# Expert lists read once into SBUF, weights loaded expert by expert

### What does this kernel compute?

```python
h = feats * rsqrt(deg_out)[:, None]
m = segment_sum(h[src], dst) * rsqrt(deg_in)[:, None]
x = m @ W_gc + b_gc + feats @ W_res + b_res
vals, idx = top_k(x @ Wg + bg, 2)
gates = softmax(vals)
# each expert e works on the nodes that picked it, at most CAP = 1024 of them
h1 = gelu(h @ w1[e] + b1[e])
h2 = h1 @ w2[e] + b2[e]
y = x + sum_over_the_2_picks(gate * h2)
z = batchnorm(y) * gamma + beta        # over the nodes
out = layernorm(feats + z)
```

### What was edited?

`lists` loses its padding and is laid out so that one contiguous load brings all 512 tiles' lists (64 experts of 8) into SBUF, as `lists_s`. VectorE copies the list of each tile from there into a ring `kept` with an operation of its own, for tile t + 5 after the result of tile t - 1, and gathers and scatters read `kept`. `place` computes the new slot with three more small operations on VectorE, two of them with a drain. The weights are loaded by a loop over the experts: those of experts 0 and 1 behind the last block's sums, those of 2 to 7 when the second gather has landed, those of expert e when the last tile of expert e - 8 has its result; `w_landed` counts the experts that are in. One piece of x follows each group of eight experts. `b1` is turned earlier, and the engines read one packed word for a tile.

```diff
-    LROWS = CAP + P
-    NSLOT = NEXP * LROWS
+    TPE = CAP // P
+    NSLOT = NEXP * CAP
...
+        LT = FB + RING * (HK + 1) * D
+        lists_s = big[:, LT:LT + NSLOT // P * 4].bitcast(I32).rearrange("p (r c) -> p r c", c=4)
...
-        list_in = [sem(f"list_in{s}") for s in range(RING)]
+        list_in, lists_kept, w_landed = sem("list_in"), sem("lists_kept"), sem("w_landed")
...
+
+            def load_weights(e, s):
+
+                sp.dma_start(w1s[:, s, :, :], w1[ds(e, 1), :, :].rearrange("e (k p) h -> p (e k) h", p=P)).then_inc(w_in[s], 16)
+                sp.dma_start(w2s[:, s, :, :], w2[ds(e, 1), :, :].rearrange("e (k p) d -> p (e k) d", p=P)).then_inc(w_in[s], 16)
+                sp.dma_start(b2s[:, s, :], b2[ds(e, 1), :].to_broadcast([P, D])).then_inc(w_in[s], 16)
+
+            sp.wait_ge(summed, NB + 2)
             for s in range(2):
-                sp.wait_ge(x_out[s], x_out_total(s))
-
-            sp.wait_ge(tiles_ready, 1)
+                load_weights(s, s)
             for s in range(2):
                 sp.wait_ge(list_out[s], 16 * list_out_total(s))
+            sp.dma_start(lists_s[:, :, :].rearrange("p r c -> p (r c)"), lists.rearrange("(p r) c -> p (r c)", p=P)).then_inc(list_in, 16)
+            for s in range(2):
+                sp.wait_ge(w_in[s], 48)
+                sp.sem_inc(w_landed, 1)
+            sp.wait_ge(tiles_ready, 1)
             last = sp.value_load(last_i[0:1, 0:1], min_val=1, max_val=TMAX)
-            with sp.Fori(0, TLOOP // RING) as i:
-                with sp.If(i * RING < last + 1):
-                    for s in range(RING):
-                        t = i * RING + s
-                        with sp.If(t < last + 1):
-                            code = sp.value_load(tile_i[0:1, 0, ds(t, 1)], min_val=0, max_val=(8 * NEXP * RING) - 1)
-                            e = sp.snap((code >> CE) & (NEXP - 1))
-                            j = sp.snap((code >> CJ) & (CAP // P - 1))
-                            ws = sp.snap(code & (RING - 1))
-                            sent, used, at = sp.to_reg(i * 16 + 16), sp.to_reg(t + 1), sp.snap(e * LROWS + j * P)
-                            sp.wait_ge(tiles_ready, 1)
-                            sp.wait_ge(y_out[s], sent)
-                            sp.wait_ge(tile_done, used)
-                            sp.dma_start(lt[:, s, :], lists[ds(at, P), :]).then_inc(list_in[s], 16)
-                            with sp.If(j == 0):
-                                sp.dma_start(w1s[:, ds(ws, 1), :, :].rearrange("p s k h -> p (s k) h"),
-                                             w1[ds(e, 1), :, :].rearrange("e (k p) h -> p (e k) h", p=P)).then_inc(w_in[s], 16)
-                                sp.dma_start(w2s[:, ds(ws, 1), :, :].rearrange("p s k d -> p (s k) d"),
-                                             w2[ds(e, 1), :, :].rearrange("e (k p) d -> p (e k) d", p=P)).then_inc(w_in[s], 16)
-                                sp.dma_start(b2s[:, ds(ws, 1), :].rearrange("p s d -> p (s d)"),
-                                             b2[ds(e, 1), :].to_broadcast([P, D])).then_inc(w_in[s], 16)
-                            with sp.Else():
-                                sp.sem_inc(w_in[s], 48)
-
-                for h, pieces in enumerate((range(0, NPC // 2), range(NPC // 2, NPC))):
-                    with sp.If(i == h + 1):
-                        for j in pieces:
-                            sp.dma_start(F[:, j * BLK7:(j + 1) * BLK7, :], blocks(xtab, j * BLK7, BLK7)).then_inc(x_in, 16)
+            sp.wait_ge(xg_in[1], 16)
+            for s in range(2, RING):
+                load_weights(s, s)
+                if s < 2 + RING // 4:
+                    continue
+                sp.wait_ge(w_in[s - RING // 4], 48)
+                sp.sem_inc(w_landed, 1)
+            with sp.Fori(1, NEXP // RING) as i:
+                for s in range(RING):
+                    e = i * RING + s
+                    freed = sp.value_load(ends_i[0:1, ds(e - RING, 1)], min_val=2, max_val=2 + TMAX)
+                    landed = sp.to_reg((i + (0 if s < 2 else 1)) * 48)
+                    sp.wait_ge(tiles_ready, 1)
+                    sp.wait_ge(y_ready, freed)
+                    load_weights(e, s)
+                    sp.wait_ge(tiles_ready, 1)
+                    sp.wait_ge(w_in[(s - 2) % RING], landed)
+                    sp.sem_inc(w_landed, 1)
+                sp.dma_start(F[:, ds((i - 1) * BLK7, BLK7), :], xtab[ds((i - 1) * (BLK7 * P), BLK7 * P), :].rearrange("(b p) d -> p b d", p=P)).then_inc(x_in, 16)
+            for s in range(RING - 2, RING):
+                sp.wait_ge(w_in[s], NEXP // RING * 48)
+                sp.sem_inc(w_landed, 1)
...
-            def fetch(t, i, s):
+            def fetch(t, s):
                 with pool.If(t < last + 1):
-                    listed, turned = pool.to_reg(i * 16 + 16), pool.to_reg(t + 1)
+                    turned = pool.to_reg(t + 1)
                     pool.wait_ge(tiles_ready, 1)
-                    pool.wait_ge(list_in[s % RING], listed)
+                    pool.wait_ge(lists_kept, turned)
                     pool.wait_ge(tx_done, turned)
-                    pool.indirect_dma_start(xg[:, s % RING, :], None, xtab, bass.IndirectOffsetOnAxis(ap=lt[:, s % RING, 0:1], axis=0)
+                    pool.indirect_dma_start(xg[:, s % RING, :], None, xtab, bass.IndirectOffsetOnAxis(ap=kept[:, s % RING, 0:1], axis=0)
                                             ).then_inc(xg_in[s % RING], 16)
...
+            act.wait_ge(built, NB * BPB + OHB)
+            act.dma_start(b1_s, b1).then_inc(b1_in, 16)
             turn_x(NPAIR - 1, 2)
             gate_exp(NPAIR - 1, (NPAIR - 1) % 2, 2)
+            act.wait_ge(b1_turned, 1)
+            nc.scalar.copy(b1T[:, :, :], bank[0][:, 0:HK * NEXP].rearrange("p (k e) -> p k e", k=HK)).then_inc(b1_ready, 1)
...
-            act.dma_start(b1_s, b1).then_inc(b1_in, 16)
-            act.wait_ge(b1_turned, 1)
-            nc.scalar.copy(b1T[:, :, :], bank[7][:, 0:HK * NEXP].rearrange("p (k e) -> p k e", k=HK)).then_inc(b1_ready, 1)
...
-            def layer1(t, i, s):
-                pe.wait_ge(w_in[s % RING], i * 48 + 48)
+            def slot_before(t):
+
+                return pe.snap(pe.value_load(tile_i[0:1, 0, ds(t, 1)], min_val=0, max_val=((XMAX + 1) << 2 * EB) - 1) & (RING - 1))
+
+            def layer1(t, s):
                 pe.wait_ge(w1_ready, t + 1)
                 pe.wait_ge(h1_ready, t * HK + HK)
                 pe.wait_ge(tiles_ready, 1)
...
-                dve.scalar_tensor_tensor(slot_f[:, 0:nb], expert[:, s, 0:nb], float(LROWS), rank[:, 0:nb], ALU.mult, ALU.add)
+                dve.tensor_copy(rank_i[:, 0:nb], rank[:, 0:nb])
+                dve.scalar_tensor_tensor(slot_f[:, 0:nb], expert[:, s, 0:nb], TPE * P / NSLOT, rank[:, 0:nb], ALU.mult, ALU.add)
+                dve.drain()
+                dve.tensor_scalar(deep[:, 0:nb], rank_i[:, 0:nb], P.bit_length() - 1, None, ALU.logical_shift_right)
                 dve.wait_ge(egap_ready, j + 1)
                 dve.tensor_scalar(gap[:, s, 0:nb], egap[:, s, 0:nb], 1.0, None, ALU.add)
                 dve.drain()
+                dve.scalar_tensor_tensor(over[:, 0:nb], deep[:, 0:nb], float(1 - NSLOT), over[:, 0:nb], ALU.mult, ALU.add)
+                dve.drain()
                 if not isinstance(j, int) or j >= 2:
                     dve.wait_ge(list_out[s], list_before(j, s))
-                dve.tensor_tensor(slot[:, s, 0:nb], slot_f[:, 0:nb], over[:, 0:nb], ALU.add)
+                dve.scalar_tensor_tensor(slot[:, s, 0:nb], slot_f[:, 0:nb], float(NSLOT // P), over[:, 0:nb], ALU.mult, ALU.add)
...
-            def stage_w1(t, i, s):
-
-                ws = dve.snap(dve.value_load(tile_i[0:1, 1, ds(t, 1)], min_val=0, max_val=RING * RING - 1) & (RING - 1))
-                dve.wait_ge(w_in[s % RING], i * 48 + 48)
+            def keep_list(x, i, s):
+
+                dve.wait_ge(y_out[s], i * 16 + 16)
+                dve.tensor_scalar(kept[:, s, :], lists_s[:, ds(x, 1), 0:3].rearrange("p r c -> p (r c)"), 0, None, ALU.logical_shift_right
+                                  ).then_inc(lists_kept, 1)
+
+            def stage_w1(t, s, e):
+
+                ws = dve.snap(e & (RING - 1))
+                landed = dve.to_reg(e + 1)
+                dve.wait_ge(tiles_ready, 1)
+                dve.wait_ge(w_landed, landed)
                 dve.wait_ge(h_done, t + 1)
                 dve.tensor_copy(w1c[s % 2], w1s[:, ds(ws, 1), :, :].rearrange("p s k h -> p (s k) h")).then_inc(w1_ready, 1)
 
-            def result(t, i, s):
-                code = dve.value_load(tile_i[0:1, 0, ds(t, 1)], min_val=0, max_val=(8 * NEXP * RING) - 1)
-                ws = dve.snap(code & (RING - 1))
-                dve.wait_ge(y_out[s], i * 16 + 16)
+            def result(t, s, ws):
                 dve.wait_ge(tile_done, t + (RING + 1))
```

(117 more changed lines are left out.)

4 lines of the change are left out of this document (removed).

### Where does the old version spend its time?

One profiled execution on the slowest core, in us unless ns is written; L12 is line 12 of the kernel. 1 busy time (PEld: TensorE's weight loads), 2 busy tenths in 40 slices (PEclk: granted clock), 3 DMA queues, 4 the chain that ended last, 5 costly groups with the idle time before them and its releaser, 6 DMA issues.

```text
span 1673.1 us, 43698 instructions
## 1 busy us (share of the span) xinstructions
PE 1498.6 (90%) x11629; PEld 1254.0 (75%) x11630; DVE 1072.7 (64%) x2372; ACT 695.5 (42%) x1579; POOL 484.8 (29%) x442
## 2 busy tenths in 40 slices
PE   4989959999999999999999993988999999999342
PEld 3777747888888888888888883877888888888342
DVE  7988897787877777878878753333333333333685
ACT  1548565343444444443434431333333333333247
POOL 5458200121121121111211204434454545554000
PEclk9999978999999999999999996999999999999675
DMA  9122110101101101110110204686766666765854
GB/s 303 60 70 78 42 36 14 39 14 50 38 13 50 38 29 34 38 50 13 38 50 13 69 15 140 210 275 194 228 218 208 197 205 213 220 195 164 304 163 154
DMA packets 163903, 187.47 MB, mean 112 GB/s; under 512 B 34052, under 2 KB 132135, under 8 KB 163698
## 3 DMA queue, kind: packets, MB, share of 16 engines
q1 hardware_dynamic: 143842, 149.93, 27.9%
q0 software_dynamic: 18144, 35.99, 7.0%
q10 hardware_dynamic: 1872, 1.02, 0.2%
HBM read 140.63 MB, written 51.34 MB: 115 GB/s over the span
## 4 chain that ended last, share of the span: by engine, by line
PE 77%; DVE 6%; POOL 4%; DMA 4%; issue 3%; ACT 3%; SPq 2%; DVEq 1%; ACTq 0%; POOLq 0%
PE banks L1016 34%; PE banks L1135 13%; PE banks L1126 12%; PE banks L1004 9%; PE banks L922 2%; POOL work L567 2%; POOL work L563 2%; PE banks L1108 2%; PE banks L1035 1%; PE banks L903 1%; ACT big L860 1%; DVE work L1231 1%; DMA lt<-lists 1%; DMA work<-ytab 1%; DMA work<-xtab,lt 1%
## 5 line engine op out<-in xcount | busy, mean ns | idle before, releaser
L1016 PE MATMUL banks<-parts_r,counts_r 128*128 128x512 f32 x2401 | 604.6, 401 | 1.0 <-issue 1.0
L1016 PEld LDWEIGHTS banks<-parts_r,counts_r 128*128 128x128 f32 x2401 | 438.8, 189 | 87.6 <-issue 1.2
L754 ACT CAST counts_r<-banks 128x784 fp32r<-128x784 f32 x392 | 300.1, 817 | 428.8 <-PE banks L1004 414.3
L1231 DVE TENSOR_TENSOR work<-edge,iota_two 128x1024 bf16<-128x1024 bf16 (+1 forms) x784 | 433.0, 622 | 47.1 <-PE banks L1004 38.2
L589 POOL DMA_INDIRECT lists<-entry,slot x98 | 120.8, 1232 | 714.7 <-DVEq L1478 640.9
L1126 PE MATMUL banks<-work 128*128 128x128 f32 x1984 | 248.1, 279 | 1.4
L1135 PE MATMUL banks<-big,work 128*128 x992 | 246.0, 391 | 0.7 <-ACT work L821 0.4
L1126 PEld LDWEIGHTS banks<-work 128*128 128x128 f32 x1984 | 235.8, 195 | 5.3 <-issue 5.2
L1135 PEld LDWEIGHTS banks<-big,work 128*128 128x128 f32 x992 | 179.4, 191 | 36.9 <-issue 9.3
L1004 PEld LDWEIGHTS banks<-work 128*128 128x128 bf16 x3136 | 152.9, 99 | 72.1 <-issue 67.6
L1004 PE MATMUL banks<-work 128*128 128x98 bf16 x3136 | 185.1, 210 | 17.1 <-DVE work L1231 9.0
(11 more groups left out here) (210 smaller groups left out, 1124.5 us busy)
## 6 DMA issues: line engine op xcount, KB each, us to landing
work<-in_L_gnn_w_dram SPq DMA_DIRECT2D x64, 512.0 KB
big<-in_L_gnn_w_dram SPq DMA_DIRECT2D x64, 512.0 KB
ytab<-zeros SPq DMA_DIRECT2D x11, 1024.0 KB
big<-in_L_gnn_b_dram SPq DMA_DIRECT2D x64, 128.0 KB
restab<-big SPq DMA_DIRECT2D x7, 896.0 KB, 4.1
big<-xtab SPq DMA_DIRECT2D x7, 896.0 KB, 11.9
res_mem<-restab SPq DMA_DIRECT2D x24, 256.0 KB, 2.8
xtab<-pair_mem SPq DMA_DIRECT2D x24, 256.0 KB, 2.2
```

Source lines behind the costliest of these rows:

```text
L754: nc.scalar.copy(counts[h][:, :, i * WB * WN:(i + 1) * WB * WN].rearrange("p b (h w) -> p h b w", h=2), built_ps[i % 2][:, :, 0:WB * WV // ...
L1016: last = pe.matmul(agg_ps[h], counts[h][:, b, :], parts[:, b, :], start=(b == 0), stop=(b == NB - 1))
L1231: return dve.tensor_tensor(hot, digits.rearrange("p (c t) -> p c t", t=2).unsqueeze(2).to_broadcast([P, c, n, 2]), iota_two[:, 0:n, :].uns ...
```

### How fast was the old version?

| what | value |
|---|---|
| time, median of 3 (lowest to highest) | 1673.73 us (1672.33 to 1673.73) |
| the profiled execution: its own time, its span | 1674.93 us, 1673.1 us |
| busy share of the span: TensorE, VectorE, ScalarE, GpSimd | 90%, 64%, 42%, 29% |
| 1180 to 1500 us, the undisturbed expert stage | 160 turning matmuls, two for a tile, so 80 tiles in 320 us: 4.0 us a tile |
| the same, 1180 to 1240 us | TensorE busy 59.55 of 60 us, granted clock 1.00, DMA 219 GB/s |
| 1060 to 1100 us | TensorE busy 34.64 of 40 us, DMA 262 GB/s |
| 1100 to 1140 us | TensorE busy 34.83 of 40 us, granted clock 0.92 |
| 400 to 980 us: idle of TensorE's weight loads put down to VectorE's one-hots (L1231) | 2.9 us |
| lists: issue of the first load, issue of the first gather | 1021.87 us, 1024.30 us |
| scatters to `ytab`: the one issued at 1072.72 us | landed after 5.11 us |
| last scatter to `ytab` issued; first load of `ytab` issued | 1552.28 us, 1555.19 us |

### What was expected?

The prediction took TensorE, busy for 99% of a 4.0 us tile, to bound the expert stage. It summed 4 (start) + 14 (stalls) - 2 (costs) = 16 us gained, or 1657.5 us, range 1651 to 1667 us.

### Did it help?

Faster: a run takes 1.8% less time than it did.

| | before | after |
|---|---|---|
| time, median of 8 runs each | 1674.05 us (1672.06 to 1675.36) | 1643.61 us (1641.19 to 1646.47) |
| ratio of the times, 95% interval | | 0.9819 (0.9809 to 0.983) |
| the profiled execution's span | 1673.1 us | 1641.5 us |
| first turned tile | 1028.75 us | 1028.68 us |
| first to last turned tile (124 steps) | 515.25 us | 483.62 us |

The kernel is 30.4 us faster, against 16 us forecast and a range that ended at 1651 us. The span of the profiled execution is 31.6 us shorter, and all of it lies in the expert stage, between its first and its last turned tile (a turned tile is one whose 128 rows TensorE has transposed; ScalarE copies it to SBUF as xT, the first layer's input).

What follows compares the result with a forecast made beforehand.

Steps and rivals of the forecast that it cites:

- the start: Start of the expert stage: loading all lists at once lets the first gather start about 1 us later, net 4 us less.
- the stalls: Two places in the expert stage where a list waits behind queued pieces of x: 8.3 and 6 us, all 14 gained.
- The step that failed: Undisturbed expert stage: the change shortens no matmuls, so gain comes only where the stage leaves its 4.0 us a tile.
- TensorE busy for 99%: Undisturbed part of the expert stage: a tile takes 4.0 us, TensorE is busy for 99% of it and bounds the kernel.
- its next tile is slow too: First stall of the expert stage: TensorE stands still and the following tile is slow, 16.35 us for two tiles, 8.3 too many.
- The costs: About 0.6 us more VectorE work for each pair of blocks, charged 1 us, and 1 us on the last two placements.
- The way to a slower kernel: VectorE waits for an earlier scatter before each list copy; at 8.5 us, 0.5 us a tile, 1718 us; chance of slower 0.07.

### Why was the prediction wrong?

The direction was right, and so were two terms of the sum, the start and the stalls, but the gain of 30.4 us was nearly double the 16 us forecast, and 1643.6 us lies below the range of 1651 to 1667 us. In the traces the gain of the expert stage is made up of three parts: 15.0 us from two stalls that are gone, 4.2 us from a quicker start, and 12.4 us from the pace of the undisturbed tiles, which the forecast had put at nothing.

**The step that failed** is this one: "Nothing in the change shortens those matmuls, so the gain can only come from the places where the stage leaves this pace." The matmuls did not get shorter, but the pace of 4.0 us a tile was not TensorE's own. A tile went through a closed loop: turned tile, copy of xT, read of the expert's number on ScalarE, first gelu, TensorE's wait for it, three register operations, second layer. The second layer's eight matmuls took 1.95 us where the same eight took 1.73 us at the head of every eighth tile. The change moves ScalarE's read ahead of the copy and takes one register operation from TensorE's sequencer. In the kernel after, the sequencer is past the wait at 1332.13 us, 0.72 us before the second layer's first weight load; in the kernel before it was 0.30 us.

Four runs bear this out. In the kernel before, moving the read alone took the time from 1675.1 to 1654.8 us. In the changed kernel, putting the read back cost 4.2 us, putting the register operation back nothing, and both together 8.8 us: the two cover for each other, so neither can be priced alone. Between 3 and 5 us of the 12.4 stay open: by the times 8.8 us came back with both, by the traces 7.5 us in the same 119 steps. TensorE's sequencer also lost one wait in each tile, that for the weights; putting it back wasn't tried.

The 12.4 us are a difference of two terms, and the forecast had neither. One pass of the loop body, eight tiles, took 32.1 us before, 30.2 us with only the read moved, and 31.2 us with the whole change. So over the 119 undisturbed steps the loop was worth some 29 us, and something in the rest of the change gave back some 15 us of them; both are estimates from these passes. For the new work in each tile the forecast had charged nothing.

The forecast took "TensorE busy for 99%" for "TensorE at its limit". The Trainium skill, in "Perfetto Trace Analysis", section "Identifying the Most-Contended Engine", says that the busy share of matmuls is no good measure of how near TensorE is to its limit, since pipelined instructions look smaller. By that rule the 99% proved nothing, and the trace agrees: from 1180 to 1300 us TensorE was busy for 99.3% of the time before and 98.9% after, with 777 matmuls recorded before and 800 after: as busy, with 3% more done.

**The start** was forecast as 4 us gained, since one load brings all lists instead of one for each tile, and gave 4.2. The one load took 4.77 us (estimate 5). The first gather started 1.5 us later (1 us in the forecast), but landed in 2.8 us instead of 4.4, so that nothing was lost at the first tile; the second was turned 1.90 us behind it instead of 6.13.

**The stalls**, two places where TensorE waits for a gather whose list is late behind pieces of x, were forecast as 14 us and gave 15.0. (The pieces of x came as three and then four in the kernel before; the text ahead of the prediction and the prediction have it the other way round, which changes no number.) The reason was right too: a list of one tile stood behind the pieces of x on the sync engine's queue. With the lists in SBUF but the bursts put back the time was 1643.8 us, the same as with the whole change; with the lists as before and the pieces spread it was 1668.0 us, 7 us less than before. In the second stall the sync engine was also held up for 6.96 us while it issued four pieces, and only then could it issue the list, which took another 6.95 us (1128.28 us); no run parts the two. The forecast's "its next tile is slow too" was the clock: TensorE had stood idle for 5.58 and 4.35 us, and the tile behind ran at a granted clock of 0.56 and 0.72. The Trainium skill, in "DMA: Bandwidth & Descriptors", section "Queues, rings and completion order", says that each DMA engine takes turns between the queues that have work. That the gathers, issued by GpSimd on another queue, came in time beside the bursts agrees with it.

**The costs**, more work for VectorE in the placement of the list entries, were forecast as 2 us and are not to be seen in the time. In `place` the three operations more are there, and the first of the tile table's matmuls came 1.2 us later (1013.13 against 1011.91 us); but the last block's x was made at the same time as before (1003.27 against 1003.31 us), so the 24 earlier pairs hid theirs, and the 1.2 us were made good by the gather that landed sooner.

**The way to a slower kernel** was that VectorE would wait in every tile for an earlier scatter to land, some 60 us in all if a scatter took 8.5 us. From 1030 to 1512 us it waited 3.0 us in all there, in seven of 121 tiles; the median scatter of the stage landed after 5.0 us. What VectorE's new order seems to cost is another thing. Its copy of w1 starts 1.04 us after the second layer's first weight load (1333.88 against 1332.85 us) where it was 0.25 us (1333.01 against 1332.77 us). After the list copy at 1332.33 us VectorE's records hold one chain of its own: branches, the read of the next tile's word (0.31 us), register operations for it, without a pause of more than 0.05 us until the copy of w1 starts 1.5 us later. The timeline of the kernel after, around 1334 us, shows what follows (start us, us, engine, line, what, idle before):

```profile
1333.88 0.77 DVE L1594 COPY work<-work 128x1024 f32 x1 [1.38 <-PE banks L1137]
...
1334.68 0.38 PE L1123 MATMUL banks<-ident,work 128*128 128x128 f32 x2
1334.98 1.86 PEld L1137 LDWEIGHTS banks<-work 128*128 128x128 f32 x16 [0.15 <-issue]
```

The copy ends at 1334.65 us and the first layer's weight loads come 0.15 us late. In this stretch tiles of 3.73 and 3.91 us follow each other, 3.82 us in the mean, while the kernel before with only the read moved ran at 3.73 us. That this copy, and VectorE's register work ahead of it, is what bounds now and where the 15 us went is read from the trace and not shown: no run took it away.

### What carries over to other kernels?

A tile that takes the same time every time may be bound by a loop of latencies through several engines, however busy the main one looks. Compare equal groups of instructions in different places: where eight matmuls take 1.95 us in one tile and 1.73 in another at the same granted clock (1.00 here), the difference is a wait. And look for "issue" idle ahead of an engine's first instruction of each tile, as the 78.5 us ahead of ScalarE's gelus here: reads into registers belong ahead of the wait that starts the chain, not between two links of it. When work moves to a helper engine, price it in every tile, against the pace and not only against the helper's idle time. Small transfers that gate the next tile don't belong on the queue that carries the large ones.

### What did the runs show of the hardware?

- A read from SBUF into a register with what belongs to it kept ScalarE's sequencer from 1331.07 to 1331.65 us, 0.58 us; the read itself took 0.27 us.
- A register operation on TensorE's sequencer takes one place of 0.1 us (1332.462, 1332.559, 1332.655 us), and it showed in the time only where the sequencer was behind: with ScalarE's read ahead of the copy one more changed nothing (1642.9 against 1643.6 us), with the read put back it cost 4.6 us (1652.4 against 1647.8 us).
- TensorE's granted clock fell behind a stall: after 5.58 us idle it was 0.56 over the next tile, which took 6.66 us instead of 3.96; in the kernel after, which has no such stall, it was 1.00 from 1040 to 1500 us.
- The sync engine itself was held up while it issued large loads: four loads of 896 KB took it 6.96 us, where a single weight load of 512 KB took 0.40 us. The timeline of the kernel before, the sync engine alone, 1114 to 1137 us:

```profile
1118.33 0.36 SPq L507 DMA_DIRECT2D lt<-lists  x1
1119.25 6.96 SPq L521 DMA_DIRECT2D big<-xtab  x4
1128.28 5.32 SPq L507 DMA_DIRECT2D lt<-lists  x3
1133.97 0.40 SPq L509 DMA_DIRECT2D work<-in_L_gnn_w_dram  x1
```
